# Attention layer of a graph network: weighted rows in a buffer of their own, buffers given back by whole groups, node work on VectorE

### What does this kernel compute?

```python
h = (x @ gat_W).reshape(n, H, C1)                       # H = 4 heads of 64
a_src = jnp.einsum('nhc,hc->nh', h, att_src)
a_dst = jnp.einsum('nhc,hc->nh', h, att_dst)
logits = jax.nn.leaky_relu(a_src[src] + a_dst[dst], negative_slope=0.2)
alpha = _segment_softmax(logits, dst, n)                # maximum, exp and sum per destination
msg = h[src] * alpha[:, :, None]
x1 = jax.ops.segment_sum(msg, dst, num_segments=n).reshape(n, H * C1) + gat_bias
x1 = _prelu(x1, prelu1_a)                               # then q, k, v products of x1
```

### What was edited?

`gat_layer` is replaced by `softmax_layer(nc, m, "g3_", True)`; the transformer layer keeps its own function, so the branches for `gat` false are never run. Weighted rows go to a second buffer `Gp` (one group), with `p` copied into its logit columns by VectorE. A gather buffer goes back when a whole group is weighted (`s_done`), with one semaphore for a buffer in place of four. All node work but one exponential and two copies is on VectorE, ahead of the logits. On TensorE a pass has all scores of `k`, half of the sums of `k-1`, the row turn, the node's turn, the other half, the node's product, and at its end the four turns of `k+1`.

```diff
+            Gp = sb("Gp", [P, UW, AGW])
...
-        s_g = [[sem(f"gath{b}{q}") for q in range(NQ)] for b in range(NBW)]
+        s_g = [sem(f"gath{b}") for b in range(NBW)]
...
                 if g >= NBW:
-                    pool.wait_ge(s_ok, g - NBW + 1)
+                    pool.wait_ge(s_done, g - NBW + 1)
                 for u in range(UW):
-                    if g >= NBW and u % QW == 0:
-                        pool.wait_ge(s_aq, (g - NBW) * NQ + u // QW + 1)
...
+            def node_gat(n):
...
+                y.chain(nc.vector.tensor_tensor(m2[:], mx[:], ls[:], ALU.max))
                 nc.vector.tensor_tensor(e[:, 0], mx[:], m2[:], ALU.subtract)
                 nc.vector.tensor_tensor(e[:, 1], ls[:], m2[:], ALU.subtract).then_inc(s_ex, 1)
                 dve.wait_ge(s_exn, n + 1)
...
+                y.chain(nc.vector.tensor_tensor(wide(v), sums[:, :, 0:HC], each(e[:, 0]), ALU.mult))
+                dve.sem_inc(s_red, 1)
+                y.chain(nc.vector.tensor_tensor(wide(v2), mine[:, :, 0:HC], each(e[:, 1]), ALU.mult))
...
+            def body(k, kq, kh, b, logits=True, agg=True, lead=True):          # VectorE
                 if agg:
                     nwin1, xb1 = load_pack(nc, m, dve, k - 1)
...
                     nc.vector.tensor_scalar(scol[:], psF, m.rcolW[:, bass.ds(k - 1, 1)], None, ALU.mult).then_inc(s_scol, 1)
+                    if gat:
+                        node_gat(base1)
...
+                    logits_more(k, b, nwin, xb, xb1 if agg else 0, xb1 * 2 + nwin1 if agg else 1)
...
+                    if gat:
+                        if agg:
+                            dve.wait_ge(s_aq, k * NQ)
+                        dve.wait_ge(s_agx, xb + 1)
+                        dve.wait_ge(s_exp, k + 1)
+                        hold(m, dve)
+                        nc.vector.tensor_copy(pf[:], p[0:1, :, UW])
+                        pw = heads(Gp[:, :, 0:ROW])
+                        nc.vector.tensor_copy(pw[:, :, :, HC], uh(p[:, :, 0:UW]))
+                        nc.vector.tensor_tensor(Gp[:, :, ROW:AGW], uh(M[:]),
+                                                cols(m.lastE, k).unsqueeze(2).broadcast_to([P, UW, H]), ALU.mult)
+                        for qd in range(NQ):
+                            us = slice(qd * QW, qd * QW + QW)
+                            last = nc.vector.tensor_tensor(pw[:, us, :, 0:HC], heads(G[:, b, us, 0:ROW])[:, :, :, 0:HC],
+                                                           uh(p[:, :, 0:UW])[:, us].unsqueeze(3).broadcast_to([P, QW, H, HC]), ALU.mult)
+                            last.then_inc(s_gp, 1)
+                        dve.wait_ge(s_gp, k * NQ + NQ)
+                        hold(m, dve)
+                        dve.sem_inc(s_done, 1)
...
+                if gat:                                                        # TensorE
+                    if logits:
+                        for u in range(UW):
+                            score(u)
+                    if agg:
+                        for u in range(UW // 2):
+                            add(u)
+                    if logits:
+                        row_turn()
+                    if agg:
+                        node_turn(base1)
+                        for u in range(UW // 2, UW):
+                            add(u)
+                        node_multiply(base1)
...
                     nc.tensor.transpose(psB[:, 1], Out[:], m.ident[0:HH, 0:HH]).then_inc(s_bt, 1)
                 if lead:
+                    turn_hot(oh[:, (b + 1) % 2], (k + 1) * NQ, s_oh, s_T, s_oT)
...
+                if agg:                                                        # ScalarE
+                    node_exp(base1)
...
                 if logits:
                     with act.If(nwin > 1):
...
+                    if gat:
+                        node(base1)
+                    act.wait_ge(s_aq, k * NQ)
+                    finish(base1)
...
                 if lead:
+                    evict(0, (k + 1) * NQ, s_T, s_oT)
                 if logits:
                     act.wait_ge(s_z, k + 1)
                     hold(m, act)
+                    nc.scalar.activation(p[:] if not gat else p, z[:], ACT.Exp).then_inc(s_exp, 1)
```

More of the change, by code:

```diff
@@ L773, in _, with softmax_layer @@
             node(base)
[L776 to L781, removed]
+def softmax_layer(nc, m, tag, gat):
+    HH = H if gat else 1
+    RW_ = AGW if gat else RW
+    SW = HC + 1 if gat else RW
+    table = m.t3 if gat else m.t4
+    LD = 16 if gat else 32
+    ST = 32 if gat else 16
+    KN = 16 if gat else 5
+    KK = 12 if gat else 9
+    NQ = UW // QW
+    GL = UW * 16
     with ExitStack() as c:
@@ L802, in gat_layer @@
+        psT, ps, psN, psO, psR = psb("psT", [P, 2, 512]), psb("ps", [P, 512]), psb("psN", [P, 512]), psb("psO", [P, 512]), psb("psR", [P, 512])
+        psB = psR[:, 256:256 + 2 * HH].rearrange("p (j h) -> p j h", j=2)
+        psF = psR[:, 272:272 + HH]
+        s_g = [sem(f"gath{b}") for b in range(NBW)]
         s_mk = [sem(f"mk{b}") for b in range(2)]
         s_win = [sem(f"win{b}") for b in range(2)]
[L804 to L809, removed]
+        (s_zero, s_oh, s_T, s_oT, s_pa, s_pu, s_aq, s_agx, s_ev, s_done, s_scol, s_pf, s_s1, s_rt, s_s2, s_bt, s_z, s_exp, s_gp,
+         s_chain, s_node, s_xch, s_xoh, s_xop, s_xT, s_xoT, s_xpa, s_xpu, s_xwin, s_own, s_used, s_red, s_ex, s_exn, s_x1, s_turn,
+         s_lt, s_prod, s_res, s_st) = (sem(n) for n in (
+             "zero", "oh", "T", "oT", "pa", "pu", "aq", "agx", "ev", "done", "scol", "pf", "s1", "rt", "s2", "bt", "z", "exp", "gp",
+             "chain", "node", "xch", "xoh", "xop", "xT", "xoT", "xpa", "xpu", "xwin", "own", "used", "red", "ex", "exn", "x1", "turn",
+             "lt", "prod", "res", "st"))
@@ L822, in passes @@
                     body(t * NBW + j, t + j // NBW, t * 2 + j // 2, j % NBW)
[L823 to L829, removed]
+            for k in range((NGW - 1) // NBW * NBW + 1, NGW):
+                body(k, k // NBW, k // 2, k % NBW, lead=k < NGW - 1)
+            body(NGW, NGW // NBW, NGW // 2, NGW % NBW, logits=False, lead=False)
         @block.gpsimd
@@ L907, in _ @@
         def _(dve):
[L908 to L916, removed]
+            yk, yn, yx = Tally(dve, s_chain), Tally(dve, s_node), Tally(dve, s_xch)
@@ new lines, in one_hot, with hot @@
+            def one_hot(k, b, quads):
+                for qd in quads:
+                    if not (isinstance(k, int) and k < 2):
+                        dve.wait_ge(s_aq if gat else s_gp, (k - 2) * NQ + qd + 1)
+                        hold(m, dve)
+                    for u in range(qd * QW, qd * QW + QW):
+                        last = hot(b, u)
+                    last.then_inc(s_oh, 1)
+            def hot(b, u):
+                return nc.vector.tensor_scalar(oh[:, b % 2, u, :], m.iota[:], relx[:, u:u + 1], None, ALU.is_equal)
@@ L955, in node_rows @@
[L955 to L966, removed]
+                y.chain(nc.vector.tensor_tensor(e[:], e[:], rs[:].unsqueeze(1).broadcast_to([P, 2, H]), ALU.mult))
@@ new lines, in node_out @@
+            def node_out(n):
+                yn.at(n * KN + 2)
+                dve.wait_ge(s_own, n * LD + LD)
+                dve.wait_ge(s_st, n * ST + ST)
+                dve.wait_ge(s_prod, n + 1)
+                hold(m, dve)
+                yn.chain(nc.vector.scalar_tensor_tensor(v[:], psO[:, 0:D], 0.0, m.row("prelu2"), ALU.min, ALU.mult))
+                yn.chain(nc.vector.scalar_tensor_tensor(o[:], psO[:, 0:D], 0.0, xa[:], ALU.max, ALU.add))
+                yn.chain(nc.vector.tensor_tensor(o[:], o[:], v[:], ALU.add))
+                dve.sem_inc(s_res, 1)
@@ new lines, in body @@
+                if lead and not gat:
+                    dve.wait_ge(s_oh, (k + 1) * NQ)
+                    yk.chain(nc.vector.tensor_copy(relx[:], cols(m.relW, k + 1)))
+                for u in range(UW):
+                    if logits and not gat:
+                        dve.wait_ge(s_pa, k * UW + u + 1)
+                        if u >= 2:
+                            dve.wait_ge(s_pu, k * UW + u - 1)
+                        weigh_columns(k, b, u, L, 2, s_pu)
+                    if lead and not gat:
+                        if u % QW == 0 and agg:
+                            dve.wait_ge(s_gp, (k - 1) * NQ + u // QW + 1)
+                            hold(m, dve)
+                        last = hot(b + 1, u)
+                        if u % QW == QW - 1:
+                            last.then_inc(s_oh, 1)
+                    if agg and not gat and u == 10:
+                        node_out(base1)
@@ new lines, in body @@
+                if logits:
+                    if not gat:
+                        dve.wait_ge(s_pu, k * UW + UW)
+                        hold(m, dve)
+                    logits_more(k, b, nwin, xb, xb1 if agg else 0, xb1 * 2 + nwin1 if agg else 1)
+                    if gat:
```

(139 more changed lines are left out.)

564 lines of the change are left out of this document (246 added, 318 removed).

### What does the profiler show before the change?

The page is one execution under the profiler, slowest core; times in us unless marked ns, Lnnn a source line. Parts: engine busy times, 40 slices in busy tenths (PEclk is TensorE's granted clock), DMA queues, the critical chain, the costliest instruction groups (busy, mean ns, idle before and its releaser), DMA issues. The chain is left out here.

```text
span 6524.9 us, 78047 instructions
## 1 busy us (share of the span) xinstructions
PE 4054.1 (62%) x16038; PEld 3036.8 (47%) x16039; DVE 2501.8 (38%) x9810; ACT 954.5 (15%) x2711; POOL 3237.5 (50%) x3401
## 2 busy tenths in 40 slices
PE   2345444454666666646566665656664888888888
PEld 1233333342444444434454444445453666666666
DVE  8233333341333333323333333333342444444444
ACT  4000000000000000001111111111110223222322
POOL 2666666646666666343333333333323455555552
PEclk6677777776776776756666666666665899888999
DMA  5333334433333333222222222222212333333332
GB/s 151 112 111 111 110 111 111 111 92 105 111 113 115 113 111 116 80 74 64 64 64 64 64 62 64 64 63 65 64 51 65 84 99 97 89 96 90 96 97 61
DMA packets 323506, 584.59 MB, mean 90 GB/s; under 512 B 82891, under 2 KB 216070, under 8 KB 322950
## 3 DMA queue, kind: packets, MB, share of 16 engines
q0 software_dynamic: 159744, 440.25, 24.7%
q1 hardware_dynamic: 144153, 125.73, 6.3%
q10 hardware_dynamic: 19056, 12.87, 0.7%
HBM read 514.81 MB, written 63.78 MB: 89 GB/s over the span
## 5 line engine op out<-in xcount | busy, mean ns | idle before, releaser
L558 POOL DMA_INDIRECT g_G<-t,srcI x1664 | 1619.8, 973 | 863.3 <-issue 478.3
L844 POOL DMA_INDIRECT g_G<-t,srcI x832 | 789.3, 949 | 1246.9 <-PE g_ps L1186 982.7
L1432 POOL DMA_INDIRECT g_G<-t,srcI x832 | 786.8, 946 | 702.3 <-PE g_ps L1774 425.0
L729 PE MATMUL g_ps<-g_G,g_oh 128*128 128x256 f32 x3328 | 894.7, 429 | 11.4 <-issue 9.1
L612 DVE TENSOR_SCALAR g_oh<-iota,g_relx,g_wx 128x128 f32<-128x128 f32 x1664 | 458.4, 351 | 1050.3 <-DMA in_endI<-ends_in 622.0
L729 PEld LDWEIGHTS g_ps<-g_G,g_oh 128*128 128x128 f32 x3328 | 730.9, 222 | 191.6 <-issue 59.0
L1148 PE MATMUL g_psA<-g_win,g_ohT 128*128 128x4 f32 x1664 | 371.0, 346 | 673.9 <-issue 552.1
L1148 PEld LDWEIGHTS g_psA<-g_win,g_ohT 128*128 128x128 f32 x1664 | 372.7, 329 | 698.1 <-issue 698.1
L1763 PE MATMUL g_psA<-g_win,g_ohT 128*128 128x257 f32 x1664 | 579.2, 434 | 188.9 <-issue 127.8
L1513 DVE CUSTOM_DVE_ANT_0 g_junk<-g_G,g_psA 128x257 f32<-128x257 f32 x832 | 350.4, 421 | 752.0 <-PE g_psA L1763 353.5
L1774 PE MATMUL g_ps<-g_G,g_oh 128*128 128x257 f32 x1664 | 550.9, 417 | 118.2 <-ACT g_stage L1882 66.9
(11 more groups left out here) (288 smaller groups left out, 4764.4 us busy)
## 6 DMA issues: line engine op xcount, KB each, us to landing
g_G<-t,srcI POOLq DMA_INDIRECT x3328
g_own<-t SPq DMA_DIRECT2D x159, 128.0 KB
t<-g_t SPq DMA_DIRECT2D x53, 132.0 KB
g_rec<-t SPq DMA_DIRECT2D x53, 132.0 KB
g_rec<-h SPq DMA_DIRECT2D x53, 128.5 KB
x<-g_o SPq DMA_DIRECT2D x53, 128.5 KB
g_rec<-x SPq DMA_DIRECT2D x53, 128.5 KB
t<-g_t4r SPq DMA_DIRECT2D x53, 128.5 KB, 2.3
```

Source lines behind the costliest of these rows:

```text
L558: pool.indirect_dma_start(G[:, b, u, :], None, table, IOA(ap=m.srcI[:, g * UW + u:g * UW + u + 1], axis=0)).then_inc(s_g[b][u // QW], 16)
L729: last = nc.tensor.matmul(ps[:, 0:D], oh[:, u, :], G[:, b, u, :], start=(u == 0), stop=(u == UW - 1))
L844: pool.indirect_dma_start(G[:, b, u, :], None, m.t3, IOA(ap=m.srcI[:, g * UW + u:g * UW + u + 1], axis=0)).then_inc(s_g[b][u // QW], 16)
L1432: pool.indirect_dma_start(G[:, b, u, :], None, m.t4, IOA(ap=m.srcI[:, g * UW + u:g * UW + u + 1], axis=0)).then_inc(s_g[b][u // QW], 16)
```

### What were the times without the change?

| what | value |
|---|---|
| profiled execution: its own time, its span | 6526.75 us, 6524.9 us |
| attention layer, first to last (memset of `t4r` to its last store) | 2799.3 to 4951.4 us |
| TensorE busy, 3150 to 3550 us | 242.09 of 400 us, granted clock 0.62 |
| VectorE, ScalarE, GpSimd busy, same stretch | 146.22, 51.90, 146.84 of 400 us |
| node products in `psO`, 2700 to 4900 us | 101.8 + 59.7 us for about 50 groups |
| DMA share of the 16 engines, 3150 to 3550 us | 0.23 |

### Faster or slower?

The kernel now needs 4.5% less time.

The changed kernel takes 6231.52 us (median of eight runs, 6213.98 to 6235.76) against 6515.58 us for the kernel before on the same chip: a ratio of 0.9554, interval 0.9533 to 0.9574. It is 284 us faster, where 170 us more had been forecast. The profiled execution spans 6246.2 us, 278.7 us less than before.

What follows compares the result with a forecast made beforehand. A 39.8 us cycle over all engines, not GpSimd's gathers, bounds each of 52 groups; 24 us PE work, 5 to 6 chain and 10 to 15 standstill give likeliest 43, 170 us more: 6,680 us, range 6,380 to 6,900.

Steps and rivals of the forecast that it cites:

- TensorE's work: Attention layer, per group: sums 10.1, scores 7.2, turns 3.5, node products 3.2 us, together 24; the change takes none away.
- Idle time while the gathers run: ScalarE sits idle 17.3 us during a burst of sixteen gathers before emptying the first turned quad; the scores wait for that.
- How much of it shows: Per group after the change: 30 us if nothing stalls, plus 10 to 15 us exposed standstill, 40 to 45, likeliest 43.
- The chain: First sum waits for row maxima, exponent, two copies and first weighted quad: an exposed stretch of 5 to 6 us.
- In one line: On TensorE, scores, half the sums, row turn, other half, node product and turns follow one another serially, 24 us.
- The standstill: ScalarE's idle stretch during the gather burst, of which 10 to 15 us per group was expected to stay exposed.
- last step: Attention layer: likeliest 43 us per group against 39.8, taken as 52 x 3.3 = 170 us more.
- The other side named in the forecast: Standstill falls where ScalarE has slack, some 5 us shows: 35 to 36 us per group, about 6,290 us; faster given 0.27.

### Why the prediction failed

**TensorE's work: right, to about a microsecond.** The forecast took 24 us of TensorE work a pass and said that the change takes none away. Measured in the middle of the layer: 25.2 us before and 25.2 us after.

**Idle time while the gathers run: there, as forecast.** It was said that ScalarE stands still while sixteen gathers run, and that the change would keep this. In the timelines ScalarE is idle 20.12 us after and 17.34 us before, and the run of gathers, the burst, takes 20 us in both. But the 17.34 us were read as the length of the standstill. ScalarE's input was there only for the last 11.5 us of them, and for 12.3 of the 20.12 us after.

**How much of it shows: wrong, and this is the step that failed.** To 24 us of work the forecast added 5 to 6 us of exposed chain, from the row maxima to the first weighted quad, and 10 to 15 us of standstill: 15 to 21 us of TensorE idle time, 43 us a pass. Measured were 10.3 us of idle time, against 15.7 us before, in passes of 35.5 and 40.9 us. Both terms were too large:

- The chain. TensorE waited 53.0 us for the weighting in 46 passes, 1.2 us a pass and not 5 to 6. "In one line" was read as exposed; but behind the row maxima TensorE still has the other half of the sums, the node product, the turns and part of the next scores to do.
- The standstill. The waits at the row turn and at the node product, the two places where TensorE now runs into it, are 237 us in 46 passes, at most 5.1 us a pass; breaking up the gathers took 4.8 us of idle time from the changed kernel. At the release of a buffer, right behind the weighting, TensorE has the rest of the scores and eight sums ahead of it, which need nothing more from ScalarE, and then the row turn and the other eight sums. VectorE's node chain needs one ScalarE exponential of 0.21 us, which came 2.5 us after the release, before ScalarE stopped; the chain then ran through inside the burst. Not in every pass: in 11 of the 46 VectorE stood still itself ahead of the logits, up to 11.0 us, and TensorE waited up to 9.9 us for its scans.

The other 3.5 to 4 us of idle time lie ahead of turns and sums, mostly with no release that the profile shows; the forecast had no term for them. (Its last step, 43 less 39.8, is 3.2 and not 3.3 us, 5 us in all.)

**The main cause.** The pass is one burst of 20 us plus the rest. Before, TensorE stopped inside the burst at the scores, which need ScalarE's copies of the turned quads: it idled 673.5 us ahead of them in the layer, and 18.4 us after. Now the scores and sums that it meets during the burst have their inputs. So it does 14.38 us of its work there, where it did 8.41 us before (means over 37 and 32 bursts), and the rest, which must hold what is left, went from 21.05 us with 16.68 us busy to 15.05 us with 10.50 us busy. The layer gained 5.2 us in each of 52 passes, 269 of the 278.7 us between the two spans. That most of this idle time is the burst's was tested: with only the gathers broken up by added waits on GpSimd, the kernel before fell to 0.9346 of its time and the changed kernel to 0.9047. This took 8.9 us of TensorE's idle time a pass from the first and 4.8 us from the second, so some 4 of the 5.4 us of idle time a pass that the change saves are the burst's.

**The other side named in the forecast came near, in part by luck.** "The standstill falls where ScalarE has slack and only some 5 us of it shows", 35 to 36 us a pass and about 6,290 us, was given as the strongest way to be faster. Measured: 35.5 us in the middle of the layer, 6231.52 us in all, and about 5 us of standstill. But that sum still held the 5 to 6 us of chain; the other 3.5 to 4 us of idle time took most of their place.

**What no single piece explains.** With the first half of the sums put behind the row turn, the changed kernel lost 1.6 us a pass (0.9681). With own rows on VectorE alone, the kernel before gained 1.3 us (0.9894); with the third one-hot quad ahead of the node rows, 0.7 us (0.9943). With only the release of the burst moved, the kernel before stayed where it was (1.0014), and the changed kernel, to half a per cent, too when its burst came later (0.9593) or ScalarE took the own rows back (0.9602).

How much TensorE work falls into the burst does not set the time by itself. The kernel before with its release moved did 11.07 us of it in the burst and had a rest of 20.45 us; the changed kernel with its sums behind the row turn did 11.72 us and had a rest of 15.77 us, with 2.2 us less idle time and 2.5 us less busy time in it, at a granted clock of 0.70 against 0.50. Which part of the new order of scores, sums and turns on TensorE and of copies on ScalarE earns the gain was not taken apart further. With the gathers broken up in both kernels a lead of 185 us stays; 1.9 us a pass of it is busy time, at a granted clock of 0.76 and not 0.67.

### What carries over to other kernels?

Where one engine stands still for a fixed stretch in every pass, count the work of the bounding engine that can go on inside that stretch, and what must follow it, not the length of its program: a more serial order can be faster if it puts independent work there. Better still, break up the stretch: added waits on GpSimd alone, which cut sixteen gathers into shorter runs, gained 6.5% in the old order and 5.3% more in the new one. Before a standstill is charged to a pass, mark in the timeline when the input of the next instruction was ready and when it started, list what every engine has in hand in between, and look at several passes: here the engine that stood still changed from pass to pass.

### What did the runs show of the hardware?

ScalarE's standstill goes with an unbroken run of sixteen indirect gathers, though the DMA engines are busy only 0.38 to 0.41 of that time: its longest wait was 22.6 us with the run whole and 8.1 us with two runs of eight, 2.6 us apart. In one burst of the kernel before no packet of the instruction queues landed, and six did behind it. The DMA view, 3840 to 3858 us and 3858 to 3878 us (queue and kind: packets, MB, share of 16 engines):

```profile
q0 software_dynamic: 699, 1.94, 40.0%
```

```profile
q1 hardware_dynamic: 576, 0.40, 7.3%
q0 software_dynamic: 48, 0.14, 2.4%
q14 instruction: 6, 0.05, 1.1%
```

It is not so in every burst. The changed kernel has one on each of its two instruction queues inside the burst that starts at 3811.91 us (3812 to 3816 us):

```profile
q8 instruction: 1, 0.02, 2.0%
q14 instruction: 1, 0.01, 0.7%
```

So that the engines run out of instructions while the gathers hold the queues is a guess that no run shows; what ScalarE lacks in that time stays open. The Trainium skill (Runtime: NRT & Kernel Launch, section "Instruction fetch mechanics") says that an engine's sequencer fetches instruction blocks through a DMA queue of its own, and that a taken branch whose target lies outside the fetched stretch makes it wait for a fetch. The trace agrees with the first in that instruction packets have queues to themselves, q8 and q14; which engine they serve it does not show. No run here shows the second: a branch put in front of ScalarE's own rows inside the burst cost nothing (0.9568 with it, 0.9602 without), but whether its target lay outside that stretch is not known.

TensorE's granted clock is 0.73 to 0.76 in the burst and 0.50 to 0.51, the lower of its two levels of 1.2 and 2.4 GHz, in the rest, in the passes cut up above, in both kernels. It falls inside the burst, after TensorE has stopped: in the changed kernel's first burst above, TensorE did nothing from 3826.75 to 3835.28 us, and the clock was 1.00 until 3828, 0.93 from 3828 to 3830 and 0.50 from 3830 us on. An exposed wait so costs more than itself. The node's four products took 2.05 us at 0.50, behind an idle stretch of 8.53 us, and 1.03 us at 1.00 where they followed other work directly.
